# A four-layer kernel with its attention reordered: keys ahead of queries, norm steps moved, gates clamped in waits, the last round on VectorE, and one wait fewer at the last chunk

### What is the reference?

```python
mod = (silu(c) @ wmod).reshape(1, 6, 1, -1)              # once for each of the two blocks
sa, ca, ga, sb, cb, gb = ...
ga = (2 * (ga >= 0) - 1) * maximum(abs(ga), 0.25)        # a gate is kept away from zero; gb too
h = layernorm(x) * (1 + ca) + sa
xn = group_norm(h)                                       # 16 groups, statistics over all tokens
q, k = l2_normalize(xn @ qw.T), l2_normalize(xn @ kw.T)  # norm over all 128 channels
v = xn @ vw.T
sim = einsum('bhnd,bhmd->bhnm', heads(q), heads(k)) * scale * dmask   # gamma_h ** (n - m), causal
y = einsum('bhnm,bhmd->bhnd', sim, heads(v)) @ ow.T + ob
x1 = h + y                                               # then group_norm and the feed-forward
...
x = x + gb * moe(h2)                                     # top 2 of 8 experts, hidden 512
...
h_t = exp(dt_t * A) * h_(t-1) + dt_t * x_t * B_t         # selective scan, 16 states, 256 channels
y_t = sum_n h_t * C_t ;  out = (y * silu(z)) @ W_out.T   # then the filter: ifft(fft(x) @ w) + bias
```

### Which lines change?

- Start: the loads get semaphores of their own; the first activation waits for its column table alone, and each block's modulation matmuls wait for their own weights. The second block's modulation is made later on TensorE and VectorE. The layer norm is applied to chunk 0 before the other chunks' statistics.
- Attention: keys are handled ahead of queries, each half with its own norm, square root and spread. For the next chunk the low parts are made in round 1 and the norms in round 3, in the middle of a round, where before they stood at the ends of rounds 0 and 1. The clamp at 1e-12 becomes a `scalar_tensor_tensor`. The square root's table is loaded early.
- The gates are clamped in two parts, ahead of the low parts of chunk 0 and after its first norm. A memset moves behind the attention.
- Last round: VectorE makes the products that GpSimd made, and TensorE adds the two halves with two matmuls.
- The frequency weights are made in another PSUM bank and later; the matmul that waited for them no longer does.
- Last chunk: its first total no longer waits for the gate of the chunk before it, whose totals lie in SBUF and not in the PSUM banks that this total writes.

```diff
-        NSM, NAT, NFF, NMO, NMA = 6, 2, 2, 5, 10
+        NSM, NAT, NFF, NMO, NMA = 2, 2, 2, 5, 10
...
                     R = NR * c + r
+                    if R == NR * NC - 1:
+                        break
                     pool.wait_ge(s["att_qs"], R + 1)
                     pool.wait_ge(s["att_sc"], 2 * R + 2)
...
                 vec.tensor_scalar(mc, mc, 1.0, None, ALU.add).then_inc(s["set_dve"], 1)
 
-            def clamp_gates():
+            def gate_sizes():
                 link(vec.tensor_scalar(gate_t[:, :, :], gates[:, :, :], 0.0, 2.0, ALU.is_ge, ALU.mult))
                 link(vec.scalar_tensor_tensor(gates[:, :, :], gates[:, :, :], -1.0, gates[:, :, :], ALU.mult, ALU.max))
                 link(vec.tensor_scalar(gates[:, :, :], gates[:, :, :], 0.25, None, ALU.max))
+
+            def gate_signs():
                 link(vec.scalar_tensor_tensor(gates[:, :, :], gate_t[:, :, :], -1.0, gates[:, :, :], ALU.add, ALU.mult))
                 vec.tensor_tensor(diag_ga[:, :], ident[:, :], gates[:, 0, :], ALU.mult)
                 vec.tensor_tensor(bias_row[:, :], bias_row[:, :], gates[:, 3, :], ALU.mult).then_inc(s["set_dve"], 1)
...
-            ln0_stats(0)
-            vec.wait_ge(s["silu_c_ready"], 1)
-            vec.tensor_copy(silu_cb[:, 0, :], silu_c[:, 0:1].to_broadcast([P, P])).then_inc(s["set_cb"], 1)
-            vec.tensor_copy(silu_cb[:, 1, :], silu_c[:, 1:2].to_broadcast([P, P])).then_inc(s["set_cb"], 1)
-            for c in range(1, NC):
-                ln0_stats(c)
-            modulation(0)
-
-            for c in range(NC):
...
+            vec.wait_ge(s["silu_c_ready"], 1)
+            vec.tensor_copy(silu_cb[:, 0, :], silu_c[:, 0:1].to_broadcast([P, P])).then_inc(s["set_cb"], 1)
+            vec.tensor_copy(silu_cb[:, 1, :], silu_c[:, 1:2].to_broadcast([P, P])).then_inc(s["set_cb"], 1)
+            ln0_stats(0)
+            ln0_apply(0)
+            ln0_stats(1)
+            modulation(0)
+            ln0_stats(2)
+            ln0_stats(3)
+            for c in range(1, NC):
+                ln0_apply(c)
             L[0] = NC
-            modulation(1)
...
             gn(0, "norm_g", "norm_b")
+            modulation(1)
...
-                for k in range(2):
-                    vec.wait_ge(s["att_hi"], 2 * c + k + 1)
-                    vec.wait_ge(s["att_sq"], 2 * c + k + 1)
+                for i, k in enumerate((1, 0)):
+                    vec.wait_ge(s["att_hi"], 2 * c + i + 1)
+                    vec.wait_ge(s["att_sq"], 2 * c + i + 1)
                     vec.tensor_tensor(qk_lo[:, 2 * (c % 2) + k, :], pY[k][:, :], qk_hi[:, 2 * (c % 2) + k, :].bitcast(F32),
...
-            def norms(c):
-                vec.wait_ge(s["att_nr"], c + 1)
-                link(vec.tensor_scalar(nrm[:, :], nrm[:, :], 1e-12, None, ALU.max))
-                vec.reciprocal(rnm[:, :], nrm[:, :]).then_inc(s["att_r"], 1)
+            def norms(c, i=None):
+
+                part = slice(0, 2 * NJ) if i is None else slice(NJ * i, NJ * i + NJ)
+                vec.wait_ge(s["att_nr"], 2 * c + (2 if i is None else i + 1))
+                n = nrm[:, part]
+                link(vec.scalar_tensor_tensor(n, n, 1e-12, n, ALU.max, ALU.max))
+                vec.reciprocal(rnm[:, part], n).then_inc(s["att_r"], 1)
...
             def values(c):
 
                 vec.wait_ge(s["att_qkv"], 3 * c + 3)
+                vec.wait_ge(s["att_rbs"], 2 * c + 1)
+                sig(vec.tensor_tensor(vp[:, :], pB[:, :], rb[:, 2 * (c % 2) + 1, :], ALU.mult), "att_vp", c + 1)
+
+            def finish(c):
+
+                vec.wait_ge(s["att_ow"], NR * (c + 1))
                 vec.wait_ge(s["att_rbs"], 2 * c + 2)
-                sig(vec.tensor_tensor(vp[:, :], pB[:, :], rb[:, 2 * (c % 2) + 1, :], ALU.mult), "att_vp", c + 1)
...
-            vec.memset(wts[:, :, :], 0.0)
             vec.tensor_copy(pick[:, :, :].rearrange("p i (h v) -> p i h v", v=DH),
                             ident[:, :].rearrange("p (h i) -> p i h", i=DH)[:, :, :, None].to_broadcast([P, DH, HEADS, DH])
                             ).then_inc(s["att_pick"], 1)
+            gate_sizes()
             qk_parts(0)
-            clamp_gates()
-            norms(0)
+            norms(0, 0)
+            gate_signs()
             values(0)
+            norms(0, 1)
...
+                        if r == 1 and o == 0 and c + 1 < NC:
+                            qk_parts(c + 1)
                         if r == 2 and o == 0 and c:
                             finish(c - 1)
-                    if c + 1 < NC and r < NR - 1:
-                        [qk_parts, norms, lambda c: None][r](c + 1)
+                        if r == 3 and o == 0 and c + 1 < NC:
+                            norms(c + 1)
                 if c + 1 < NC:
                     values(c + 1)
 
-            vec.wait_ge(s["fr_mm"], 2)
-            vec.tensor_copy(g_freq[:, 0, :], pH0[:, 0:P]).then_inc(s["fr_sb"], 1)
-            vec.tensor_copy(g_freq[:, 1, :], pH1[:, 0:P]).then_inc(s["fr_sb"], 1)
...
+            vec.wait_ge(s["att_qs"], NR * NC)
+            vec.wait_ge(s["att_zs"], NR * NC - 1)
+            vec.tensor_tensor(ZA[:, :, :], Qsb[:, 2:4, :], S[:, DH - 2:DH, :], ALU.mult).then_inc(s["att_zl"], 1)
             finish(NC - 1)
             gn(1, "ffn_g", "ffn_b")
+            vec.wait_ge(s["fr_mm"], 2)
+            vec.tensor_copy(g_freq[:, 0, :], pQ[:, 0:P]).then_inc(s["fr_sb"], 1)
+            vec.tensor_copy(g_freq[:, 1, :], pQ[:, P:2 * P]).then_inc(s["fr_sb"], 1)
+            vec.wait_ge(s["exp_A"], 1)
+            vec.scalar_tensor_tensor(a_neg[:, :, :], a_neg[:, :, :], -2.0, a_neg[:, :, :], ALU.mult,
+                                     ALU.add).then_inc(s["neg_A"], 1)
+            vec.memset(wts[:, :, :], 0.0)
             vec.wait_ge(s["fft_mm"], 1)
-            vec.scalar_tensor_tensor(w_fft[:, :], pH0[:, 0:P], 1.0 / D, gates[:, 3, :], ALU.mult, ALU.mult).then_inc(s["fft_w"], 1)
-            vec.wait_ge(s["exp_A"], 1)
-            vec.tensor_scalar(a_neg[:, :, :], a_neg[:, :, :], -1.0, None, ALU.mult).then_inc(s["neg_A"], 1)
...
-            act.dma_start(w_mod[:, 0, :], a["w_mod0"]).then_inc(s["ld_small"], 16)
...
+            act.dma_start(w_mod[:, 0, :], a["w_mod0"]).then_inc(s["ld_mod0"], 16)
...
-            act.dma_start(w_mod[:, 1, :], a["w_mod1"]).then_inc(s["ld_small"], 16)
-            act.wait_ge(s["ld_small"], 16 * NSM)
+            act.dma_start(w_mod[:, 1, :], a["w_mod1"]).then_inc(s["ld_mod1"], 16)
+            act.wait_ge(s["ld_cols"], 16)
...
+            def norms(c, i):
+                act.wait_ge(s["att_ss"], 2 * c + i + 1)
+                nc.scalar.activation(nrm[:, NJ * i:NJ * i + NJ], pY[1 - i][:, 0:NJ], ACT.Sqrt).then_inc(s["att_nr"], 1)
+
+            def spread(c, i):
+                act.wait_ge(s["att_rb"], 2 * c + i + 1)
+                if c >= 2:
+                    act.wait_ge(s["att_x2"], c - 1)
+                nc.scalar.copy(rb[:, 2 * (c % 2) + 1 - i, :], pY[1 - i][:, :]).then_inc(s["att_rbs"], 1)
+
+            act.wait_ge(s["ld_small"], 16 * NSM)
+            nc.scalar.activation(nrm[:, 0:1], group_avg[:, 0:1], ACT.Sqrt)
             xn_of(0, 0)
             qk_parts(0)
+            norms(0, 0)
+            spread(0, 0)
+            norms(0, 1)
             xn_of(0, 1)
-            norms(0)
-            spread(0)
...
-                    if c + 1 < NC and r < NR - 1:
-                        [qk_parts, norms, spread][r](c + 1)
+                    if R == 0:
+                        spread(0, 1)
+                    if c + 1 < NC and r == 0:
+                        qk_parts(c + 1)
+                    if c + 1 < NC and r >= 2:
+                        [norms, spread][r - 2](c + 1, 0)
+                        [norms, spread][r - 2](c + 1, 1)
...
-            pe.wait_ge(s["ld_small"], 16 * NSM)
-            pe.wait_ge(s["set_cb"], 2)
-            for l in range(2):
+            def modulation(l):
+                pe.wait_ge(s[["ld_mod0", "ld_mod1"][l]], 16)
...
+
+            modulation(0)
+            pe.wait_ge(s["ld_ident"], 16)
             for c in range(NC):
-
                 if c == 1:
-                    pe.wait_ge(s["set_dve"], 1)
+                    modulation(1)
...
-            pe.wait_ge(s["set_dve"], 2)
+            pe.wait_ge(s["ld_small"], 16 * NSM)
+            pe.wait_ge(s["set_dve"], 1)
             gn(0)
             warm(pH0, 3)
             pe.wait_ge(s["ld_attn"], 16 * NAT)
             pe.wait_ge(s["set_pool"], 1)
-            pe.wait_ge(s["att_pick"], 1)
+            pe.wait_ge(s["set_dve"], 2)
...
-                for k in range(2):
+                for k in (1, 0):
...
+            def norms(c, i):
+
+                k = 1 - i
+                pe.wait_ge(s["att_sq"], 2 * c + i + 1)
+                pe.wait_ge(s["att_lo"], 2 * c + i + 1)
+                for j in range(NJ):
+                    ins = mm(pY[k][:, j:j + 1], q2[:, k, j * P:(j + 1) * P], ones[:, 0:1], start=True, stop=True)
```

(121 more changed lines are left out.)

### What does the profiler show before the change?

How to read it: one execution, slowest core, us unless ns; L and a number is a source line. 1 busy time by engine, 2 the same in 40 slices (tenths; PEclk the granted TensorE clock), 3 DMA queues, 4 the chain that set the end, 5 groups by cost and what they waited for, 6 DMA issues and landing times.

```text
span 597.6 us, 6802 instructions
## 1 busy us (share of the span) xinstructions
PE 473.6 (79%) x2328; PEld 331.8 (56%) x2328; DVE 428.5 (72%) x725; ACT 342.2 (57%) x455; POOL 353.8 (59%) x251
## 2 busy tenths in 40 slices
PE   3777887878999999998898988879889585085565
PEld 3465555543578888676675677756677331042223
DVE  4758698974435325039898899998799988849973
ACT  0442332233455635679998999888999466233300
POOL 3216967765521323305677659798577988749561
PEclk9979889889989999999999999999999778579999
DMA  8700000000000000310676853567637658501000
GB/s 291 280 1 0 1 1 1 2 0 0 1 0 2 1 1 1 104 41 35 156 162 124 195 136 92 131 157 177 157 90 175 144 115 216 145 37 70 18 0 18
DMA packets 15586, 48.93 MB, mean 82 GB/s; under 512 B 2305, under 2 KB 7809, under 8 KB 12609
## 3 DMA queue, kind: packets, MB, share of 16 engines
q0 software_dynamic: 3024, 22.02, 18.3%
q1 hardware_dynamic: 11952, 25.57, 12.8%
q10 hardware_dynamic: 576, 0.92, 0.5%
HBM read 25.31 MB, written 1.18 MB: 44 GB/s over the span
## 4 chain that ended last, share of the span: by engine, by line
PE 32%; DVE 32%; POOL 12%; ACT 10%; issue 8%; DMA 5%; POOLq 0%; ACTq 0%; DVEq 0%
DVE Hs L777 9%; PE pO L1233 8%; DVE pCT L764 5%; DVE S L672 5%; PE pY L1287 3%; POOL ZS L388 3%; PE pH L1221 3%; DMA Acc<-ZS 3%; DVE pH L671 3%; ACT gel L975 3%; ACT dA L987 2%; PE pH L1223 2%; PE pH L1222 2%; ACT L987 2%; POOL ln_x L358 2%
## 5 line engine op out<-in xcount | busy, mean ns | idle before, releaser
L1233 PEld LDWEIGHTS pO<-w_e,gel 128*128 128x128 f32 x1024 | 122.1, 192 | 13.8 <-issue 8.7
L1233 PE MATMUL pO<-w_e,gel 128*128 128x128 f32 x1024 | 124.7, 276 | 1.2 <-DVE X L748 1.0
L777 DVE TENSOR_TENSOR_SCAN Hs<-dA,HL,pCT 128x512 f32<-128x512 f32 x96 | 117.7, 1267 | 6.0 <-POOL Zev L388 2.6
L975 ACT ACTIVATE gel<-pH,b_e 128x512 f32<-128x512 f32 x128 | 86.3, 688 | 40.4 <-PE pH L1223 39.6
L388 POOL TENSOR_TENSOR ZS<-Hs,Crow 128x1024 f32<-128x1024 f32 x32 | 77.4, 2432 | 32.8 <-DVE Hs L777 32.6
L987 ACT ACTIVATE dA<-dt,a_neg 128x512 f32<-128x512 f32 x128 | 81.9, 711 | 21.3 <-DVE Hs L777 21.0
L764 DVE TENSOR_TENSOR pCT<-u,pB 128x1024 f32<-128x1024 f32 x64 | 78.3, 1224 | 20.9 <-PE pB L1312 19.9
L1221 PE MATMUL pH<-h2h,w_e1h 128*128 128x512 f32 x128 | 58.1, 454 | 20.4 <-ACT gel L975 19.4
L388 POOL TENSOR_TENSOR Zev<-Hs,Crow 128x1024 f32<-128x1024 f32 x26 | 62.8, 2420 | 16.8 <-DVE Hs L777 16.5
L748 DVE SCALAR_TENSOR_TENSOR X<-pO,wts,X 128x128 f32<-128x128 f32 x128 | 35.9, 343 | 42.6 <-PE pO L1233 42.5
L444 POOL TENSOR_TENSOR ZA<-Qsb,S 128x1024 f32<-128x1024 f32 x16 | 38.0, 2376 | 33.4 <-DVE S L672 30.9
(11 more groups left out here) (224 smaller groups left out, 874.2 us busy)
## 6 DMA issues: line engine op xcount, KB each, us to landing
Crow<-c_rows SPq DMA_DIRECT2D x32, 512.0 KB, 4.2
Acc<-ZS POOLq DMA_DIRECT2D x12, 1024.0 KB, 8.8
Acc<-Zev POOLq DMA_DIRECT2D x9, 1024.0 KB, 8.6
w_e<-in_w_e SPq DMA_DIRECT2D x2, 2048.0 KB, 10.9
X<-in_x SPq DMA_DIRECT2D x4, 256.0 KB, 7.4
out<-h2T SPq DMA_DIRECT2D x4, 256.0 KB, 2.5
S<-in_w_mod ACTq DMA_DIRECT2D x2, 384.0 KB, 5.0
w_cx<-in_conv_row SPq DMA_DIRECT2D x1, 512.0 KB, 9.4
```

The source lines that it names most:

```text
L777: vec.tensor_tensor_scan(Hs[:, 2 * o + d, 0:w], dA[:, 4 * (p % 2) + 2 * o + d, 0:w], pU[:, d, 0:w], HL[:, d, n:n + 1] if c else 0.0, ALU.m ...
L975: nc.scalar.activation(gel[:, n % NG, 0:w], pH[n % 2][:, 0:w], ACT.Gelu_apprx_tanh, bias=b_e1[:, NK * e + k:NK * e + k + 1]).then_inc(s["m ...
L1233: ins = mm(pO[:, j * P:(j + 1) * P], gel[:, n % NG, j * P:(j + 1) * P], w_e2[:, NK * (g % E) + k, :], start=(k == 0 and j == 0), stop=(k = ...
```

### How fast was the old version?

| what | value |
|---|---|
| median of 2 runs | 596.53 us (596.42 to 596.64) |
| the profiled execution | 599.63 us, span 597.6 us |
| PE (TensorE matmul) busy | 473.6 us, 79% |
| DVE (VectorE) busy | 428.5 us, 72% |
| POOL (GpSimd) busy | 353.8 us, 59% |
| ACT (ScalarE) busy | 342.2 us, 57% |
| chain that ended last, by engine | PE 32%, DVE 32%, POOL 12%, ACT 10%, DMA 5% |

### Did it help?

Run time went down by 3.5%.

| | before | after |
|---|---|---|
| median | 597.54 us (595.92 to 601.72, 10 runs) | 577.07 us (574.96 to 579.33, 11 runs) |
| the profiled execution | 599.63 us, span 597.6 us | 577.07 us, span 575.0 us |

The changed kernel is faster: the ratio of the times is 0.9646, with a 95% interval of 0.9618 to 0.9675. The medians differ by 20.5 us, the two profiled spans by 22.6 us: the profiled execution of the kernel before lies 2.1 us above its median.

What follows compares the result with a forecast made beforehand. It took a serial chain led by VectorE to bound the kernel up to the experts, and VectorE again in the scan's last chunk. Gains of 3 + 4.5 + 8 + 1.5 + 6 = 23 us gave 573.5 us, range 566 to 582 us.

Steps and rivals of the forecast that it cites:

- Start: Kernel start: VectorE's 3.08 us stand for a silu, itself waiting for the second modulation weights, goes; 3 us gained.
- First norms: First norms: keys alone need half the 3.78 us spread behind VectorE's 4.56 us wait, clamps fill waits; 4.5 us gained.
- Rounds: Attention rounds: low parts and norms a round later find inputs ready; 8 us gained after about 1 us per chunk allowed.
- End of the attention: Attention's end: VectorE and two matmuls replace GpSimd's product and sum, behind VectorE's 3.69 us stand; 1.5 us gained.
- Last chunk: Selective scan's last chunk: VectorE's 9.25 us gate wait goes, but GpSimd's product still holds a later scan; 6 us gained.
- The way to the other side: Attention: TensorE and GpSimd become the limit, scan step re-waits; gains of only 1 us, stalls to 600 us.

Runs made afterwards that it cites:

- a second trace of the old rounds: The kernel before with only the last chunk's first total no longer waiting for the gate products of the chunk before: 588.01 us, ratio 0.9840.

### Why the forecast came out near the measured time, step by step

The forecast was 573.5 us in a range of 566 to 582 us; 577.07 us were measured. The main causes, shown by runs: the steps for the next chunk now lie where their inputs are ready (put back to their old places alone, in the changed kernel, the time rose from 577.07 to 587.86 us, with two runs near 585 us and two near 590 us), and the last chunk's first total no longer stands in TensorE's queue for GpSimd's gate (that one wait taken out of the kernel before gave 588.01 us against 597.54 us). That the sum of five gains came so near is partly luck. Its terms for the start and the first norms were 4.0 us too large together, its term for the last chunk was 2.2 us too small, and its terms for the rounds and the end of the attention lie within what two traces of the same old code differ by.

- *Start, 3 us forecast, 1.36 us measured: the step that failed most in proportion.* The forecast took VectorE's 3.08 us of waiting for the silu as a saving. The wait went, but the load of the second chunk of tokens was hidden behind it: that chunk's statistics began at 9.82 us before and at 9.67 us after, now with 0.69 us of waiting for the load. A wait that ends together with another one is not worth its length. The 1.36 us that were won fit two moves that the trace shows: the first chunk is normalized in that gap (1.11 us), and the second modulation's copies come behind the group norm. No run separates the two. In four more traces of the new start this stretch took 22.08 to 23.58 us, which is 0.5 to 2.1 us less than the 24.12 and 24.14 us in two traces of the old one.
- *First norms, 4.5 us forecast, 2.11 us measured.* Spreading half as much came as forecast. The step that failed is what stands beside it: by coming earlier the clamp fell beside GpSimd's products of the convolution weights and took 1.75 us for four numbers per partition. Behind it TensorE stood 1.70 us and then spread at a granted clock of 0.50. In the kernel with the same start and the old places in the rounds the clamp was held for 1.61 us, TensorE stood 1.54 us, the clock stayed at 1.00, and the stretch took 10.36 us and not 11.93 us; with GpSimd's products held back and nothing else changed it took 8.89 us, and the kernel 573.50 us. So the collision, which the forecast did not see, costs about 1.5 us, and the lower clock of this execution about as much again; what brought the clock down stays open. The kernel before took 14.04 us, 5.15 us more than the 8.89 us, but its spread of 3.78 us ran at 0.50 too, so not all of that is the change's.
- *Rounds, 8 us forecast, 9.32 us measured, or 7.5 us against a second trace of the old rounds.* The mechanism holds. With the old places alone, these rounds took 92.23 us, against 83.45 us after and 92.77 and 90.99 us in two traces with the rounds of the kernel before. The allowance of about 1 us a chunk for a new wait on the key spread was near: 1.88, 1.62 and 0.23 us. The clamp's own length, which the forecast counted too, shrank because of its place and not its form: inside the rounds it took 0.89, 0.55 and 1.87 us before and 0.17, 0.43 and 0.45 us after, and the old form put back into the changed kernel took the same 0.43 us.
- *End of the attention, 1.5 us forecast, 2.03 us measured, or 1.4 us against the second trace.* VectorE's product took 1.23 us where GpSimd's product and sum took 2.35 and 1.26 us, and TensorE adds the two halves. No run changed this part alone, so the cause is read from the traces and not shown.
- *Last chunk, 6 us forecast, 8.16 us measured: the term that was too small.* VectorE's whole stand of 9.25 us went. The forecast held back 3.25 us for GpSimd's product behind the gate; only 1.10 us came back: when VectorE reached that scan (511.64 us), GpSimd's product had 0.96 us to go (to 512.60 us) and ScalarE's decay tile 1.00 us (to 512.64 us).
- *The way to the other side, TensorE or GpSimd as the new limit of the rounds at up to 600 us, did not come.* In chunk 2 after, VectorE was busy 20.41 of 21.70 us, TensorE 19.09 us and GpSimd 18.32 us, so VectorE leads. In chunk 1 GpSimd was as busy as VectorE (20.50 and 20.45 of 22.80 us), so there VectorE no longer leads.

The clamp fits a rule of the Trainium skill. Its page SBUF — State Buffer, section Who interferes with whom, says that a VectorE instruction with two SBUF inputs contends with a GpSimd instruction that reads SBUF, that `tensor_scalar` can contend too, and that whoever issues first holds the shared ports for its whole instruction. The traces agree: clamps that started beside a GpSimd product ended with it, within 0.05 us, in both forms, and the clamp without one took 0.16 us. In the first norms they show one thing more: there the clamp began during the first of two GpSimd products (27.46 to about 28.72 us) and ended only with the second (29.94 us).

### What carries over to other kernels?

Before a wait is counted as a gain, look up what the same engine would wait for next: here, with a wait of 3.08 us gone, the next work began only 0.15 us sooner, since its load was not there. A wait in an in-order queue costs whatever is queued behind it, so ask of each one whether the data it guards are touched at all by the instruction that waits; here one unneeded line cost 9.5 us. And when small steps on the critical path are moved earlier, check which GpSimd products they land beside: with one pair that was not urgent held back, the kernel took 3.6 us less, of which about 1.5 us are the held clamp's by the traces. Before a difference between two traces is given to the change, look at a second trace of the same code: the old rounds took 92.77 us in one and 90.99 us in another.

### What did the runs show of the hardware?

- The clamp of 128x4 or 128x8 numbers on VectorE took 0.16 or 0.17 us with GpSimd idle, and up to 1.9 us beside a GpSimd product of SBUF operands: it ended with that product (72.88 + 0.43 = 73.31 us, the product 70.93 + 2.36 = 73.29 us). A negation of 128x32 elements after the attention took 2.17 us in the same way in its new form, and 2.35 us in its old one. VectorE's products with one input in PSUM were not held: they took 0.70 us beside GpSimd too. Nor were the statistics of one SBUF tile, which in the changed kernel took 0.69 us (at 68.06 us, beside a product from 67.00 to 69.36 us).
- Eight matmuls of the spread took 2.08 us at a granted clock of 0.50 (1.2 GHz) and 1.16 us at 1.00 (2.4 GHz). The clock fell at different points of the same stage: in the changed kernel near the end of 1.70 us almost without matmuls; in the kernel before while the matmuls of the norms ran (1.00 from 30.9 to 31.2 us, 0.55 from 31.2 to 31.5 us); and in the kernel with the old places not at all, though TensorE stood 1.54 us there. So these traces do not show that the clamp's delay is what brought it down.
